# Lower one-hots that add their tile's base in the comparison

## Chip, cores and metric

The kernel runs on one core of one Trainium2 chip. The metric is the time of one execution on the device, in microseconds; less is better.

## What is computed

Two graph networks run one after the other over the same graph of 6250 nodes and 106250 edges with 128 features a node, each with a residual and a layer norm ahead of it. The first has three layers, each of which averages its neighbours' features, that is, a sum over the edges by their target:

```python
for i in range(N_LAYERS):
    xp = jax.nn.relu(x @ lin_w[i].T + lin_b[i])
    msg = xp[src]
    agg = jax.ops.segment_sum(msg, dst, num_segments=n) / cnt
    h = agg @ linl_w[i].T + linl_b[i] + x @ linr_w[i].T
    if i != N_LAYERS - 1:
        h = _layernorm(jax.nn.relu(h), ln_g[i], ln_b[i])
    x = h
```

The second has a message for each edge and an update for each node; the change does not touch it. The edges come sorted by their target.

## The kernel before

**The adjacency as matmuls.** The kernel does not gather for the first network. It builds the matrix of edge counts between sources and targets once, in bf16, and multiplies features by it. Targets are taken in tiles of 8 (TW), two tiles a pair, 392 pairs (PAIRS). A block has 16 pairs (PB), 256 targets, and there are 25 blocks (NBK). The edges lie in columns of 128 (one edge a partition), sorted, so that a pair reads the few columns that its targets' edges fall into. The first three columns of each pair are handled in straight code; where a pair has more, a loop (`make_further`) runs over the extra columns.

**One-hots.** An edge from node s to node t contributes to the matrix as a product of two one-hots. The first, in `mov`, marks the source's tile and place within eight together with the target's place (lines 1220 and 1222, from `code` and `place`). The second, in `lo`, is 128 wide and marks the rest of source and target: `line` holds for each edge a number that, less the base of the tile (128 times the tile's number, from `base`), is the place to mark; any other number marks nothing. For the third column and for the second tile the comparison reads `iota` shifted by 128, so that one base serves both tiles of the pair. In the kernel before, GpSimd makes the difference for three columns at a time, `rel = line - base` (line 490, `place_pair`), and DVE compares `iota` with a column of `rel` (line 1208, `make_lo`), three instructions a pair, one of 256 and two of 128 elements. `make_further` makes its own differences on DVE (line 1244), signals `ext_rel` and waits for it.

**Order.** Every engine runs its own program. `run_steps` goes over the blocks of the three layers, two blocks in a turn of its loop. In the first layer each step of DVE makes the one-hots of the next block's 16 pairs (`make_hot`) with parts of the block before's layer norm between them (`measure`, `normalise`, `split_parts`). PE multiplies a pair's one-hots into ps_x or ps_b (`make_pair`, four matmuls of 400 columns, and two more for each extra round) and then sums nine pieces of the current block (`sum_tile`, ps_h), ACT copies the product into the ring. One-hots have four slots: DVE waits on `built` before it writes the slot of the pair four before; PE waits on `hot`. GpSimd's `place_pair` waits on `built` too, and DVE waits on `pooled` before line 1208. Every fourth pair, DVE, PE and GpSimd load the next four pairs' first and last columns into registers (line 333). Columns and tiles are thus register values: an instruction that reads `code[:, first + k]` needs its address worked out by the engine's sequencer just before it, one that reads a fixed column of `rel` does not. The other two layers read the finished matrix back from DRAM and make no one-hots.

On GpSimd's queue, `place_pair` stands behind the start's row splits and ahead of a transfer that waits for `rc_kept`, which comes in the second layer.

Of the kernel before, what the change touches and what calls it, by code (L numbers as in the profile page):

```python
# [8 lines left out]
P = 128  # L9
# [21 lines left out]
PAIRS = NPAD // (2 * TW)  # L31
# [24 lines left out]
def gnn_kernel(nc, x, src, dst, src_c, dst_c, dst_t, dst_g, dst_r, edge_attr, consts, codes, bases,  # L56
               mats, rows, cols, out):
    ctx = ExitStack()
    with ctx:
        def sb(name, shape, dt=F32):  # L60
            return ctx.enter_context(nc.sbuf_tensor(name, shape, dt))

        def sem(name):
            return ctx.enter_context(nc.semaphore(name))
# [56 lines left out]
        own_h = own[:, :].bitcast(BF16)  # L121
        lo = own_h[:, 0:4 * 512].rearrange("p (s c) -> p s c", s=4)
        mov = own_h[:, 4 * 512:4 * 512 + 12 * WIDE].rearrange("p (s k c) -> p s k c", s=4, k=3)
        rel = sb("rel", [P, 5, 4])
        ext = onehot[:, :, :, :].rearrange("p s k n -> p (s k n)").bitcast(BF16)
        ext_lo = ext[:, 0:256].rearrange("p (s c) -> p s c", s=2)
        ext_mov = ext[:, 256:256 + 2 * WIDE].rearrange("p (s c) -> p s c", s=2)
# [65 lines left out]
        xt_out = sem("xt_out")  # L193

        hot, built, evac = sem("hot"), sem("built"), sem("evac")
        pooled = sem("pooled")
        ext_hot, ext_used, ext_rel = sem("ext_hot"), sem("ext_used"), sem("ext_rel")
        left_sum, left_less, left_made = sem("left_sum"), sem("left_less"), sem("left_made")
        adj_out = [sem("adj_out0"), sem("adj_out1")]
        adj_in = [sem("adj_in0"), sem("adj_in1")]  # L200
# [266 lines left out]
        @block.gpsimd  # L467
        def _(pool):
            pool.sem_inc(m_relu, RING)
            pool.wait_ge(ends_made, 1)  # L470
            pool.dma_start(ends_dram.rearrange("r (g k) -> g r k", k=K), ends_f[:, :, :]).then_inc(ends_out, 16)
            pool.wait_ge(ends_out, 16)
            pool.dma_start(ends[:, :, 0:NC], ends_dram.rearrange("(o r) c -> o r c", o=1)).then_inc(ends_in, 16)
            pool.wait_ge(in_row, 16)
            split_rows(pool, slice(1, len(ROWS)), rows_split)
            pool.dma_start(dst_f[:, :].bitcast(I32), dst).then_inc(in_dst, 16)

            pairs = Pairs(pool, "pool")
            pool.wait_ge(in_con, 48)
            pool.wait_ge(spans, 2)  # L480

            def place_pair(pair, i):

                if i % 4 == 0:
                    pairs.load(pair)
                r = i % 4
                if not isinstance(pair, int) or pair >= 4:
                    pool.wait_ge(built, pair - 3)
                first = pairs.first(r)
                pool.tensor_tensor(rel[:, r, 0:3], line[:, bass.ds(first, 3)],  # L490
                                   base[:, bass.ds(pair * 2, 1)].broadcast_to([P, 3]), ALU.subtract) \
                    .then_inc(pooled, 1)

            def place_block(pair, n):
                for i in range(n):
                    place_pair(pair + i, i)

            place_block(0, PB)
            with nc.Fori(1, NBK - 1, engines=[pool.engine]) as b:
                place_block(b * PB, PB)  # L500
            place_block((NBK - 1) * PB, PAIRS - (NBK - 1) * PB)

            pool.wait_ge(rc_kept, 1)
            pool.dma_start(rc_dram, stage[0:NT, 0:P]).then_inc(rc_out, 16)
            pool.wait_ge(win_made, 1)
            pool.dma_start(win_dram, win_s[:, :]).then_inc(win_out, 16)
            pool.wait_ge(win_out, 16)
            pool.dma_start(win[:, :, 0:2], win_dram.rearrange("(o g) c -> o g c", o=1)).then_inc(win_in, 16)

            pool.wait_ge(summed_up, 3 * NBK - 1)  # L510
            pool.wait_ge(rc_out, 16)
            pool.dma_start(cnt, rc_dram.rearrange("t p -> (t p)").partition_broadcast(P)).then_inc(cnt_in, 16)  # L512
            pool.wait_ge(summed_up, 3 * NBK)
            pool.memset(agg, 0.0).then_inc(cleared, 1)
            pool.wait_ge(averaged, LAST.ended(LEAD))
            pool.wait_ge(tab_out, 16 * (NBK + 1))
            with pool.Fori(0, SUPER) as j:
                for s in range(RING):
                    pool.wait_ge(m_relu, j * RING + s + 1)
                    pool.wait_ge(idx_in[s], (j + 1) * 16)  # L520
                    pool.sem_inc(passed, 1)
                    for k in range(K):
                        pool.indirect_dma_start(  # L523
                            rows_g[:, s, k, :], None, table,
                            bass.IndirectOffsetOnAxis(ap=idx[:, s, k:k + 1], axis=0),
                        ).then_inc(gathered[s], 16)
# [519 lines left out]
        def _(dve):  # L1046
# [157 lines left out]
            pairs.load_over()  # L1204
            dve.wait_ge(in_mat, 32)

            def make_lo(to, shift, column, at):
                return dve.tensor_scalar(to, iota[:, shift:shift + to.shape[-1]], rel[:, at, column:column + 1], None,  # L1208
                                         ALU.is_equal)

            def make_hot(pair, i):

                if i % 4 == 0:
                    pairs.load(pair)
                r = i % 4
                if not isinstance(pair, int) or pair >= 4:
                    dve.wait_ge(built, pair - 3)
                first = pairs.first(r)
                for k in range(3):
                    dve.tensor_scalar(mov[:, r, k, 0:CODES], iota[:, :], code[:, bass.ds(first + k, 1)], None,  # L1220
                                      ALU.is_equal)
                dve.tensor_tensor(mov[:, r, :, CODES:WIDE],  # L1222
                                  con[:, C_IOTA:C_IOTA + TW].rearrange("p (a t) -> p a t", a=1)
                                  .broadcast_to([P, 3, TW]),
                                  place[:, bass.ds(first, 3)].rearrange("p (k a) -> p k a", a=1)
                                  .broadcast_to([P, 3, TW]), ALU.is_equal)
                dve.wait_ge(pooled, pair + 1)
                make_lo(lo[:, r, 0:P], 0, 0, r)
                make_lo(lo[:, r, P:3 * P], 0, 1, r)
                make_lo(lo[:, r, 3 * P:4 * P], P, 2, r).then_inc(hot, 1)  # L1230
                with dve.If(first + 2 < pairs.end(r)):  # L1231
                    with dve.Fori(first + 2, pairs.end(r)) as c:
                        make_further(c, pair * 2, 2)

            def make_further(c, t, n):
# [3 lines left out]
                for k in range(n):  # L1239
# [1 line left out]
                                      ALU.is_equal)  # L1241
                    dve.tensor_scalar(ext_mov[:, k, CODES:WIDE], con[:, C_IOTA:C_IOTA + TW],
                                      place[:, bass.ds(c + k, 1)], None, ALU.is_equal)
                    last = dve.tensor_scalar(rel[:, 4, k:k + 1], line[:, bass.ds(c + k, 1)],
                                             base[:, bass.ds(t + k, 1)], None, ALU.subtract)
                last.then_inc(ext_rel, 1)
                dve.wait_ge(ext_rel, e + 1)
                for k in range(n):
                    last = make_lo(ext_lo[:, k, :], 0, k, 4)
                last.then_inc(ext_hot, 1)  # L1250
                pairs.used()

# [283 lines left out]
```

## Time and profile before

| | |
|---|---|
| median of 3 runs | 3113.74 us (3107.38 to 3118.86) |
| profiled execution | 3102.56 us, its span 3100.8 us |
| PE busy | 2685.4 us (87%), granted clock 0.949 on average |
| DVE busy | 1479.8 us (48%) |
| ACT busy | 715.6 us (23%) |
| GpSimd busy | 1011.8 us (33%) |

Busy times are sums over the whole run and hide that its stages differ. The page's 40 slices, of 77.5 us each, show DVE at 70 to 80% in the first thirteen slices and at 10 to 40% behind them, and GpSimd at 10% in the first and above 70% in the last stage, where it issues gathers. PE is at 80 to 90% nearly everywhere. A line's row has the count, the busy time, the mean of one instruction, and the idle time of its engine just before such instructions with what ended it. "issue" there means that the profile shows nothing that the engine waited for. Neighbouring instructions of DVE overlap in the profile: the start of one to the start of the next is the time it costs, and that is less than its duration.

### The profile page before, as it was taken

Reading aid. Unit: us, or ns where it says so; the run is one execution under the profiler, and the core shown is the slowest. Engines: PE = TensorE matmul, PEld = TensorE weight load, DVE = VectorE, ACT = ScalarE, POOL = GpSimd, SP = SyncE. Lnnn points to the kernel's source line nnn. Section 1 sums busy time; section 2 is a strip of 40 time slices with the busy share of each in tenths; the row PEclk is TensorE's granted clock in tenths of the full one; section 3 lists DMA queues with packets and bytes.
Section 4 is the critical chain, followed back from the end, with each engine's and each line's share of the span. In section 5 each row is a group of like instructions: output and inputs, shape, how many; then the busy total and the mean of one; then the engine's idle time right before and its main releaser. Section 6 shows DMA issues by size and latency. Waiting matters only on the chain.

```text
span 3100.8 us, 76107 instructions
## 1 busy us (share of the span) xinstructions
PE 2685.4 (87%) x23636; PEld 2302.9 (74%) x23637; DVE 1479.8 (48%) x5163; ACT 715.6 (23%) x1057; POOL 1011.8 (33%) x1243
## 2 busy tenths in 40 slices
PE   2598888888898999999999999788888888888896
PEld 2366666666666899998999998677778777777785
DVE  8687787778887211211222222343444444444443
ACT  1243444344443111111111111111212121111121
POOL 2011111011110000000000000777777777777775
PEclk8799999999999999999999999898999999999998
DMA  3032222222222654554555555544545454545452
GB/s 123 19 133 91 91 93 101 101 114 91 91 93 98 226 193 179 204 197 163 198 202 203 202 199 170 162 138 152 155 149 156 137 164 149 154 144 154 149 165 79
DMA packets 160912, 448.15 MB, mean 145 GB/s; under 512 B 55725, under 2 KB 109627, under 8 KB 151258
## 3 DMA queue, kind: packets, MB, share of 16 engines
q1 hardware_dynamic: 120954, 381.69, 34.3%
q0 software_dynamic: 27008, 58.26, 7.0%
q10 hardware_dynamic: 12768, 6.42, 0.7%
q14 instruction: 147, 1.20, 0.1%
q8 instruction: 35, 0.57, 0.1%
HBM read 348.30 MB, written 97.98 MB: 144 GB/s over the span
## 4 chain that ended last, share of the span: by engine, by line
PE 43%; POOL 17%; DVE 16%; issue 14%; DVEq 5%; DMA 5%; ACT 1%; SPq 0%; POOLq 0%; ACTq 0%
PE ps_h L545 28%; POOL rows_g L523 17%; PE ps_t L545 4%; DVE own L1208 4%; DVE own L1220 4%; DMA rows_g<-table,idx 2%; DVEq L333 2%; DMA idx<-src 2%; PE ps_h L774 1%; PE ps_x L545 1%; PE ps_x L808 1%; PE ps_b L545 1%; DVEq L1231 1%; PE ps_b L808 1%; DVE own L1222 1%
## 5 line engine op out<-in xcount | busy, mean ns | idle before, releaser
L545 PE MATMUL ps_h<-ring,tab 128*128 128x256 bf16 (+1 forms) x11025 | 1284.2, 272 | 9.6 <-DMA ring<-adj_dram 6.9
L545 PEld LDWEIGHTS ps_h<-ring,tab 128*128 128x128 bf16 x11025 | 1065.7, 99 | 183.2 <-issue 8.7
L523 POOL DMA_INDIRECT rows_g<-table,idx x832 | 870.3, 1046 | 259.3 <-issue 246.3
L490 POOL TENSOR_TENSOR rel<-rows_g 128x3 f32 (+1 forms) x392 | 113.5, 290 | 838.5 <-PE ps_x L545 429.3
L1220 DVE TENSOR_SCALAR own<-iota,rows_g 128x392 bf16<-128x392 f16 x1176 | 306.0, 316 | 134.8 <-issue 100.4
L774 PE MATMUL ps_h<-onehot,tab 128*128 x2432 | 307.0, 286 | 8.0 <-DVE ring L1400 7.0
L774 PEld LDWEIGHTS ps_h<-onehot,tab 128*128 128x128 f32 x2432 | 298.2, 202 | 9.3 <-issue 9.1
L512 POOL DMA_DIRECT2D ring<-rc_dram x1 | 0.6, 579 | 880.9 <-PE ps_h L545 880.9
L545 PE MATMUL ps_x<-own 128*128 128x400 bf16 x784 | 178.2, 345 | 90.1 <-DVE own L1208 83.9
L987 ACT ACTIVATE tab<-ps_t 128x1024 f32<-128x1024 f32 x104 | 106.4, 1023 | 572.0 <-PE ps_t L790 572.0
L1208 DVE TENSOR_SCALAR own<-iota,rel 128x128 bf16<-128x128 f16 (+1 forms) x1176 | 237.5, 257 | 0.0
L910 ACT ACTIVATE ring<-ps_x 128x800 bf16<-128x800 f32 x196 | 164.1, 837 | 288.3 <-PE ps_x L545 288.3
L910 ACT ACTIVATE ring<-ps_b 128x800 bf16<-128x800 f32 x196 | 164.1, 837 | 198.6 <-PE ps_b L545 198.5
L1406 DVE SCALAR_TENSOR_TENSOR onehot<-con,dst_f 128x1024 f32 x152 | 194.3, 1278 | 12.7 <-issue 11.9
L1301 DVE SCALAR_TENSOR_TENSOR small<-ps_t,rc,small 128x128 f32<-128x128 f32 x147 | 44.9, 346 | 315.2 <-PE ps_t L545 297.5
L992 ACT ACTIVATE tab<-rows_g 128x1024 f32<-128x1024 f32 x104 | 109.8, 1056 | 338.2 <-DVE rows_g L1431 333.6
L808 PE MATMUL ps_b<-tab 128*128 x1848 | 135.8, 234 | 56.4 <-DVE tab L1422 54.9
L545 PE MATMUL ps_b<-own 128*128 128x400 bf16 x784 | 175.3, 341 | 9.5 <-DVE own L1208 9.2
L545 PEld LDWEIGHTS ps_x<-own 128*128 128x128 bf16 x784 | 71.0, 100 | 149.9 <-issue 68.0
L808 PE MATMUL ps_x<-tab 128*128 x1800 | 132.0, 229 | 57.5 <-DVE tab L1422 54.2
L808 PEld LDWEIGHTS ps_b<-tab 128*128 x1848 | 122.9, 105 | 67.0 <-issue 62.1
L808 PEld LDWEIGHTS ps_x<-tab 128*128 x1800 | 117.1, 103 | 71.5 <-issue 66.5
(181 smaller groups left out, 2528.7 us busy)
## 6 DMA issues: line engine op xcount, KB each, us to landing
ring<-adj_dram SPq DMA_DIRECT2D x48, 3136.0 KB, 10.2
adj_dram<-ring SPq DMA_DIRECT2D x24, 3136.0 KB, 9.9
tab<-edge_attr SPq DMA_DIRECT2D x104, 512.0 KB
tab<-dst_t SPq DMA_DIRECT2D x104, 512.0 KB
rows_g<-table,idx POOLq DMA_INDIRECT x832
small<-xt_dram SPq DMA_DIRECT2D x72, 128.0 KB, 2.2
xt_dram<-small SPq DMA_DIRECT2D x48, 128.0 KB, 1.7
ring<-x SPq DMA_DIRECT2D x7, 448.0 KB, 8.6
```

The costliest lines, as they stand in the source:

```text
L333: self.eng.load(self.r, span[0:1, bass.ds(pair, 4), :].rearrange("o t c -> o (t c)"))
L490: pool.tensor_tensor(rel[:, r, 0:3], line[:, bass.ds(first, 3)], base[:, bass.ds(pair * 2, 1)].broadcast_to([P, 3]), ALU.subtract) \
L523: pool.indirect_dma_start(rows_g[:, s, k, :], None, table, bass.IndirectOffsetOnAxis(ap=idx[:, s, k:k + 1], axis=0),).then_inc(gathered[s] ...
L545: return nc.tensor.matmul(at, lhs, rhs, start=start, stop=stop, skip_group_check=True)
L774: last = nc.tensor.matmul(ps_a[:, bass.ds(v % 2, 1), 0:P], rows_of(k), hs[:, :, k, :], start=(k == 0), stop=(k == K - 1))
L808: last = nc.tensor.matmul(acc[:, k * P:(k + 1) * P], onehot_t[:, bass.ds(q % 2, 1), k * P:(k + 1) * P], q_parts[:, part, bass.ds(n * P, P) ...
L910: nc.scalar.activation(ring[:, par, :, i * 2 * TW:(i + 1) * 2 * TW].rearrange("p s (k t) -> p s k t", k=2), got.rearrange("p k (s t) -> p ...
L987: nc.scalar.activation(eat, ps_t[:, :], ACT.Copy).then_inc(eat_made, 1)
L992: nc.scalar.activation(msg[s % 2], rows_g[:, s, :, :].rearrange("p k f -> p (k f)"), ACT.Relu) \
L1208: return dve.tensor_scalar(to, iota[:, shift:shift + to.shape[-1]], rel[:, at, column:column + 1], None, ALU.is_equal)
L1220: dve.tensor_scalar(mov[:, r, k, 0:CODES], iota[:, :], code[:, bass.ds(first + k, 1)], None, ALU.is_equal)
L1406: dve.scalar_tensor_tensor(onehot[:, bass.ds(v % 2, 1), :, :].rearrange("p s k n -> p (s k) n"), con[:, C_IOTA:C_IOTA + P].rearrange("p (a ...
```

## The change

The subtraction is folded into the comparison: `make_lo` becomes `(iota + base) == line`, with `base` and `line` as two numbers per partition of one DVE instruction, each at a column given by a register. GpSimd's `place_pair` with its loop and register loads, the buffer `rel`, the semaphores `pooled` and `ext_rel` and DVE's waits on them go. In `make_further` the two subtractions go with their wait, and the comparisons get the same two numbers.

```diff
-        rel = sb("rel", [P, 5, 4])
...
-            pairs = Pairs(pool, "pool")
-            pool.wait_ge(in_con, 48)
-            pool.wait_ge(spans, 2)
-
-            def place_pair(pair, i):
-
-                if i % 4 == 0:
-                    pairs.load(pair)
-                r = i % 4
-                if not isinstance(pair, int) or pair >= 4:
-                    pool.wait_ge(built, pair - 3)
-                first = pairs.first(r)
-                pool.tensor_tensor(rel[:, r, 0:3], line[:, bass.ds(first, 3)],
-                                   base[:, bass.ds(pair * 2, 1)].broadcast_to([P, 3]), ALU.subtract) \
-                    .then_inc(pooled, 1)
...
-            place_block(0, PB)
-            with nc.Fori(1, NBK - 1, engines=[pool.engine]) as b:
-                place_block(b * PB, PB)
-            place_block((NBK - 1) * PB, PAIRS - (NBK - 1) * PB)
...
-            def make_lo(to, shift, column, at):
-                return dve.tensor_scalar(to, iota[:, shift:shift + to.shape[-1]], rel[:, at, column:column + 1], None,
-                                         ALU.is_equal)
+            def make_lo(to, shift, t, c):
+
+                return dve.tensor_scalar(to, iota[:, shift:shift + to.shape[-1]], base[:, bass.ds(t, 1)],
+                                         line[:, bass.ds(c, 1)], ALU.add, ALU.is_equal)
...
-                dve.wait_ge(pooled, pair + 1)
-                make_lo(lo[:, r, 0:P], 0, 0, r)
-                make_lo(lo[:, r, P:3 * P], 0, 1, r)
-                make_lo(lo[:, r, 3 * P:4 * P], P, 2, r).then_inc(hot, 1)
+                make_lo(lo[:, r, 0:P], 0, pair * 2, first)
+                make_lo(lo[:, r, P:3 * P], 0, pair * 2, first + 1)
+                make_lo(lo[:, r, 3 * P:4 * P], P, pair * 2, first + 2).then_inc(hot, 1)
...
-                    last = dve.tensor_scalar(rel[:, 4, k:k + 1], line[:, bass.ds(c + k, 1)],
-                                             base[:, bass.ds(t + k, 1)], None, ALU.subtract)
-                last.then_inc(ext_rel, 1)
-                dve.wait_ge(ext_rel, e + 1)
-                for k in range(n):
-                    last = make_lo(ext_lo[:, k, :], 0, k, 4)
+                    last = make_lo(ext_lo[:, k, :], 0, t + k, c + k)
                 last.then_inc(ext_hot, 1)
```

## Rows read from the trace of the kernel before

**Rows 1.** One stretch: busy us (count) of PE, PEld, DVE, ACT, POOL; PEclk, DMA
```profile
130.00:1000.00 870.00, 761.25 (x5639) 550.64 (x5640) 699.14 (x3585) 363.77 (x505) 111.56 (x388) 0.96 0.24 97
```

**Rows 2.** PE's longest wait, 100 to 1000 us: total us, times, longest
```profile
PE ps_x L545 <- DVE own L1208: 83.9, 47, 6.3
```

**Rows 3.** DVE by line: count, busy us, mean ns, idle us before, releasers
```profile
L1220 DVE TENSOR_SCALAR own<-iota,rows_g 128x392 bf16<-128x392 f16 x1176 | 306.0, 316 | 134.8 <-issue 100.4 <-PE ps_b L545 20.2 <-PE ps_x L545 11.3
```

**Rows 4.** Timeline of DVE, 420 to 431.5 us: start, length, what, idle before
```profile
420.14 0.60 DVE L1331 TENSOR_SCALAR small<-small,mv,rstd 128x128 f32<-128x128 f32 x2
421.09 0.79 DVE L1220 TENSOR_SCALAR own<-iota,rows_g 128x392 bf16<-128x392 f16 x3 [0.35 <-issue]
...
421.89 0.61 DVE L1208 TENSOR_SCALAR own<-iota,rel 128x128 bf16<-128x128 f16 x3
422.41 0.78 DVE L1220 TENSOR_SCALAR own<-iota,rows_g 128x392 bf16<-128x392 f16 x3
...
426.34 0.31 DVE L1240 TENSOR_SCALAR onehot<-iota,rows_g 128x392 bf16<-128x392 f16 x1
...
427.43 0.41 DVE L1208 TENSOR_SCALAR onehot<-iota,rel 128x128 bf16<-128x128 f16 x2
```

**Rows 5.** Chain of waits, 438 to 443.5 us: start, length, DVE's sequencer steps
```profile
439.31 0.06 DVEq L1220
...
439.57 0.04 DVEq L1227
...
439.83 0.13 DVEq L1231
...
441.34 0.13 DVEq L1231
...
442.56 0.12 DVEq L1231
```

**Rows 6.** Single lines: count, shortest/median/longest ns, first and last start us
```profile
L333 DVEq TENSOR_LOAD <-rows_g x98: 594/606/2080, 128.0 to 990.8; - x98
...
L1220 DVE TENSOR_SCALAR own<-iota,rows_g x1176: 305/316/344, 128.8 to 995.9; 128x392 bf16<-128x392 f16 x196
L1220 DVEq FUSED_REGOPS  x784: 57/57/78, 128.8 to 994.9; - x196
...
L1227 DVEq ALU_OP  x352: 40/45/45, 180.5 to 971.5; - x176
...
L1244 DVEq FUSED_REGOPS  x126: 57/99/117, 132.3 to 977.8; - x126
...
L1244 DVEq ALU_OP  x48: 45/45/45, 202.8 to 964.9; - x48
...
L1208 DVE TENSOR_SCALAR own<-iota,rel x1176: 236/249/285, 129.6 to 996.6; 128x128 bf16<-128x128 f16 x196
...
L1331 DVE TENSOR_SCALAR small<-small,mv,rstd x147: 337/345/2545, 199.1 to 1942.0; 128x128 f32<-128x128 f32 x147
```

**Rows 7.** GpSimd's subtraction by shape, columns as in rows 3
```profile
L490 POOL TENSOR_TENSOR rel<-rows_g 128x3 f32 x368 | 106.0, 288 | 710.6 <-PE ps_x L545 407.7 <-PE ps_b L545 303.0
```

**Rows 8.** DVE's lines by shape, columns as in rows 3
```profile
L1208 DVE TENSOR_SCALAR own<-iota,rel 128x128 bf16<-128x128 f16 x784 | 193.6, 247 | 0.0
...
L1208 DVE TENSOR_SCALAR own<-iota,rel 128x256 bf16<-128x256 f16 x392 | 109.1, 278 | 0.0
...
L1344 DVE TENSOR_SCALAR tab<-small 128x256 f32 x66 | 19.4, 294 | 9.6 <-DVE small L1343 1.7
...
L1344 DVE TENSOR_SCALAR tab<-small 128x128 bf16<-128x128 f32 x3 | 0.7, 226 | 0.1
```

**Rows 9.** Timelines of GpSimd and DVE, 1938.5 to 1945 us
```profile
1939.13 5.32 POOL L514 MEMSET ring<- 128x6272 f32 x1 [11.23 <-PE ps_h L545]
...
1941.78 0.16 DVE L1328 RECIPROCAL rstd<-std 128x1 f32<-128x1 f32 x1 [0.25 <-ACT std L930]
1941.98 2.54 DVE L1331 TENSOR_SCALAR small<-small,mv,rstd 128x128 f32<-128x128 f32 x1
```

More of the change, by code:

```diff
@@ L195, in gnn_kernel @@
         hot, built, evac = sem("hot"), sem("built"), sem("evac")
-        pooled = sem("pooled")
-        ext_hot, ext_used, ext_rel = sem("ext_hot"), sem("ext_used"), sem("ext_rel")
+        ext_hot, ext_used = sem("ext_hot"), sem("ext_used")
         left_sum, left_less, left_made = sem("left_sum"), sem("left_less"), sem("left_made")
@@ L476, in _ @@
             pool.dma_start(dst_f[:, :].bitcast(I32), dst).then_inc(in_dst, 16)
-            pairs = Pairs(pool, "pool")
-            pool.wait_ge(in_con, 48)
-            pool.wait_ge(spans, 2)
-            def place_pair(pair, i):
-                if i % 4 == 0:
-                    pairs.load(pair)
-                r = i % 4
-                if not isinstance(pair, int) or pair >= 4:
-                    pool.wait_ge(built, pair - 3)
-                first = pairs.first(r)
-                pool.tensor_tensor(rel[:, r, 0:3], line[:, bass.ds(first, 3)],
-                                   base[:, bass.ds(pair * 2, 1)].broadcast_to([P, 3]), ALU.subtract) \
-                    .then_inc(pooled, 1)
-            def place_block(pair, n):
-                for i in range(n):
-                    place_pair(pair + i, i)
-            place_block(0, PB)
-            with nc.Fori(1, NBK - 1, engines=[pool.engine]) as b:
-                place_block(b * PB, PB)
-            place_block((NBK - 1) * PB, PAIRS - (NBK - 1) * PB)
             pool.wait_ge(rc_kept, 1)
```

## Prediction

> **What bounds the kernel now.** I first read the busy times of the stretch in which the changed lines lie. All lower one-hots are made between about 130 and 1000 us [rows 1]: there PE is busy 761 us, DVE 699 us and GpSimd 112 us of 870; line 1208's last one starts at 996.6 [rows 6], and the 2100 us behind hold nothing of the change. So the whole effect is made in the first layer, where DVE turns 392 pairs of node tiles into one-hots and PE multiplies them.
>
> Next come the waits, to see which of PE and DVE ends last. Before ps_x alone PE waited 83.9 us, 47 times, for the one-hots of line 1208 [rows 2]. DVE, the other way, waited for PE to free a slot 20.2 + 11.3 = 32 us before line 1220, while the largest part of its idle time there, 100.4 us, is "issue", that is, nothing but its own instruction stream [rows 3]. So DVE sets the pace of this stage, and PE follows.
>
> Then the timeline of DVE, to see what a pair costs. A pair starts with line 1220 at 421.09 and the next at 422.41 [rows 4]: 1.32 us for three long one-hots, the short ones and three of line 1208. Line 1208 takes 0.52 us of it (421.89 to 422.41).
>
> Last the chain of waits and the rows of DVE's sequencer, which works out register addresses and waits ahead of the engine ("DVEq"). Successive branches of line 1231, one a pair, lie 1.22 us apart (441.34, 442.56) [rows 5]. So the sequencer needs 1.22 us a pair where the engine needs 1.31 to 1.32, and every four pairs it also loads registers, which takes 606 ns [rows 6]. At 421.09, behind such a load, the engine sat idle 0.35 us on "issue" [rows 4]. So four pairs take the engine 4 x 1.31 = 5.24 us and 0.35 of idling, 5.60 in all; the sequencer fills them with 4 x 1.22 = 4.88 and 0.72 for the load with its address and gaps. It is the later of the two. What the change asks of the sequencer is then as important as what it asks of the engine.
>
> **The change, part by part.**
>
> **GpSimd's subtraction** goes: 368 of the 392 are one shape of 288 ns, and they stood idle for PE in between [rows 7]. DVE's line 1208 never idled for them: its idle time is 0.0 [rows 8]. Nothing on GpSimd's queue moves up to any use: what follows are transfers that wait for a row of the second layer. So this saves nothing on the path. Its cover today is DVE's own work on the pair: with that gone there would be a wait, but the wait is removed too.
>
> **The second per-partition number on the engine.** Now line 1208 takes 247 ns for 128 elements and 278 for 256 [rows 8]: 31 ns for 128 more, four elements in a step of about 1 ns. No row shows a two-byte form with two such numbers. The nearest is line 1331, with two, on 128 four-byte elements: 345 ns [rows 4, 6]; line 1344, without any, takes 226 for 128 and 294 for 256 [rows 8], two elements a step. Line 1331 waited out the GpSimd memset (it took 2.54 us and ended when that did) [rows 9], while line 1328, begun under the same memset, took its usual 0.16. That line 1331 alone is held I read as the mark of a fast form: an inference, but a plain one-element form has no reason to differ from line 1328. So two numbers leave the fast form on and add a fixed price. Two of line 1331 take 0.60 us together, so the second starts 0.60 - 0.345 = 0.255 us after the first; two of line 1208 take 0.41, so 0.16 [rows 4]. Of the 0.095 between them 0.035 is the slower stream (68 against 31 ns for 128 elements [rows 8]), and 0.06 the second number. Three a pair: +0.19 us, a pair of 1.50 us. The bounds: nothing, if the number is free here, and, if two numbers drop the form to one element a step, about +0.10, +0.20 and +0.10, a pair of 1.71 us. A gain is excluded, as nothing is taken from these instructions. I take +0.19, by the row that was held up.
>
> The Trainium skill, page "VectorE: DVE Perf Modes", section "Mode 4×_2P — both tricks at once", says that the second operation runs in pipeline slices of its own, so that it costs no rate. That agrees with the memset's row; the page gives no price of a second number, and by it alone line 1208 would stay at 247 and 278 ns, which is the lower bound above.
>
> **The addresses.** Line 1208 reads fixed columns of rel today; after the change each of its three instructions reads base and line at columns held in registers, so the sequencer has to work out two addresses for each. Line 1220's step with one address takes 57 ns; line 1244, which also has two register columns, has steps of 57, 99 and 117 ns (least, median, most), and in 48 of 126 cases one of 45 ns more [rows 6]. From line 1220's step to line 1227's lie two steps with the instructions they serve, 0.26 us (439.31 to 439.57) [rows 5], so 0.13 each, and line 1227 to line 1231 is another 0.26 (439.57 to 439.83) with the 45 ns step, a copy and three bare instructions of line 1208 [rows 5, 6], so about 0.05 for each bare one. A step of 57 ns thus adds about 0.08 us and one of 99 about 0.12. Line 1227's own step (45 ns, about 0.08 with its gap), the count for the wait on GpSimd, goes. Per pair: least 3 x 0.08 - 0.08 = +0.16; middle 3 x 0.12 - 0.08 = +0.28, and I take 0.29, since a 45 ns step comes in now and then; most 3 x 0.20 = +0.60 (117 + 45 with gaps, nothing saved). Less than nothing is excluded, because three address steps replace one count.
>
> **The extra columns** (63 rounds of two): each loses two subtractions and a semaphore's round trip. A round now runs from 426.34 to 427.43 and through two of line 1208, 1.42 us [rows 4]; without the subtractions and the wait, and with two dearer line 1208, about 1.18. That is 63 x 0.24 = 15 us less.
>
> **The sum.** Four pairs: engine 4 x 1.50 = 6.00; sequencer 4 x (1.22 + 0.29) + 0.72 = 6.76. The sequencer stays the later one, so its price counts: 392 x 0.29 = 114 us. Less 15 for the extra columns. Of the 32 us in which DVE waited for PE I take 20 to be swallowed, since PE is then ahead more often. Net +79 us. The profiled execution ran 3102.6 us (span 3100.8), so 3182; it lies 11 us below the median of 3113.7, on which +79 gives 3193 us.
>
> Ends: least, engine 6.00 and sequencer 4 x 1.38 + 0.72 = 6.24, 0.64 us over 5.60, 98 times: 63 - 15 - 32 = +16, 3130 us. Most: 392 x 0.60 - 15 = +220, 3334 us.
>
> **The rivals.**
> - Hidden: the second number is free and the registers are shared so well that the sequencer stays near 1.25 us a pair. 392 x 0.03 = 12, less 15 and less some waits: 3100 to 3125 us. For it: the engine's fast form holds [rows 9]. Against it: the 57 ns steps for each single address of line 1220, which are not shared even there [rows 6]. 0.11.
> - One element a step: engine 4 x 1.71 = 6.84, level with the sequencer's 6.76, so that each waits for the other now and then, and with 0.3 us as now behind a load a group takes 7.1: 98 x (7.1 - 5.6) = 147, less 35, +112, 3226 us. It is inside my range, and would differ in the mean of the 256-element form: 480 ns or more instead of 340. 0.14.
> - Dear addresses, each with an extra step: 3290 us and up. 0.07.
> - Faster, by one mechanism: GpSimd's 392 subtractions hold what the fast DVE forms need, each for its 288 ns, and DVE is stretched by that much. Then 113 us come back, the net is 79 - 113 = -34, 3080 us; it decides once more than (79 + 16) / 392 = 0.24 us of each subtraction lay on DVE. For it: line 1331 held up by the memset [rows 9]. Against it: line 1220's 1176 instructions go from 305 to 344 ns, median 316 [rows 6], so none lost over 28 ns; 392 times that is 11 us. 0.04. The Trainium skill, page "SBUF — State Buffer", section "Who interferes with whom", has this as a rule: the pair of ports is shared by DVE's two-port forms and GpSimd, and the later one "fully blocks". By that the whole 113 us could come back; the trace agrees for the memset (2.54 us instead of 345 ns) and shows next to nothing of it here.
>
> **How the numbers follow.** Forecast with its own spread, 3135 to 3290 us: 0.64; one element a step, in the same span: 0.14; dearer 0.07; hidden 0.11; faster 0.04. The likeliest time is 3193 us. The range 3135 to 3290 holds 0.78. A measurement tells half a per cent, some 16 us, from no change: slower by more has 0.64 + 0.14 + 0.07 = 0.85, within it 0.11, faster 0.04.
>
> **What would show it.** After the change the 128- and 256-element forms of line 1208 (now line 1183 or so) should take about 310 and 340 ns. The sequencer should show three address steps for each pair there, branches of a pair 1.45 to 1.55 us apart, and idle time on "issue" before line 1220's counterpart should rise well above 100 us. The last pair, now at 996.6 us [rows 6], should end near 1075. Waits of PE for the one-hots should rise by tens of us. The 2100 us behind should not change. I am wrong if a pair stays at 1.32 us, or if PE's waits for DVE do not grow.

## The result, and the profile after

The changed kernel takes 3116.62 us (median of 20 runs, 3104.04 to 3122.26), the kernel before 3100.65 us (20 runs, 3092.68 to 3118.86): a ratio of 1.0047, interval 1.0036 to 1.0058. It is slower, by 16 us and not by 79, and lies below the range that I gave (3135 to 3290).

The changed lines have new numbers: line 1208 is now 1184, 1220 is 1196, 1222 is 1198, 1240 and 1242 are 1215 and 1217, 1331 is 1301, and PE's helper 545 is 520. First the stretches, in the columns of [rows 1]: the stage of the one-hots and all that lies behind it.

```profile
130.00:1000.00 870.00, 745.94 (x5459) 528.92 (x5460) 744.57 (x3383) 356.01 (x493) 0.00 (x0) 0.96 0.23 93
1000.00:3110.00 2110.00, 1893.38 (x17928) 1725.90 (x17925) 705.46 (x1409) 343.97 (x541) 870.12 (x837) 0.96 0.51 169
```

GpSimd is idle in the stage, DVE is busy 745 us where it was 699, and PE gets through less in the same 870 us: 5459 matmuls for 5639. Below are DVE's two lines from 130 to 1050 us, with line 1184's shapes apart (columns as in [rows 3, 8]).

```profile
L1196 DVE TENSOR_SCALAR own<-iota,rows_g 128x392 bf16<-128x392 f16 x1173 | 306.1, 317 | 104.7 <-issue 76.4 <-PE ps_b L520 17.6 <-PE ps_x L520 7.9
L1184 DVE TENSOR_SCALAR own<-iota,rows_g 128x128 bf16<-128x128 f16 x784 | 240.9, 307 | 0.0
L1184 DVE TENSOR_SCALAR own<-iota,rows_g 128x256 bf16<-128x256 f16 x392 | 133.2, 340 | 0.0
```

Both shapes are 60 to 62 ns longer than in [rows 8], as forecast. But the idle time on "issue" before line 1196 did not rise from the 100.4 us of [rows 3]; it fell to 76.4. That one row contradicts the prediction, and the experiments start from it. Line 1184 by itself, in the columns of [rows 6]:

```profile
L1184 DVEq FUSED_REGOPS  x1566: 53/57/105, 129.4 to 1023.9; - x196
L1184 DVE TENSOR_SCALAR own<-iota,rows_g x1176: 301/309/348, 129.7 to 1024.8; 128x128 bf16<-128x128 f16 x196
```

DVE's sequencer has 1566 address steps here: 126 are for the extra columns and 1440 for the 392 pairs, four or three a pair, the first of them mostly 99 ns and the others 57. The last pair's one-hots start at 1024.8 us, 28 us after the 996.6 of before [rows 6]. PE's wait for them up to 1090 us, beside [rows 2] (which stays at 83.9 us up to there):

```profile
PE ps_x L520 <- DVE own L1184: 111.2, 79, 6.5
```

The pace of a pair, in the columns of [rows 4], and further down an extra round, from 401.04 to 402.22:

```profile
428.60 0.79 DVE L1196 TENSOR_SCALAR own<-iota,rows_g 128x392 bf16<-128x392 f16 x3 [0.32 <-PE ps_b L520]
...
430.10 0.78 DVE L1196 TENSOR_SCALAR own<-iota,rows_g 128x392 bf16<-128x392 f16 x3
...
431.60 0.79 DVE L1196 TENSOR_SCALAR own<-iota,rows_g 128x392 bf16<-128x392 f16 x3
...
401.04 0.31 DVE L1215 TENSOR_SCALAR onehot<-iota,rows_g 128x392 bf16<-128x392 f16 x1
...
402.22 0.78 DVE L1196 TENSOR_SCALAR own<-iota,rows_g 128x392 bf16<-128x392 f16 x3
```

A pair takes 1.50 us, an extra round 1.18 us: both are the prediction's figures. So these parts cost what they were said to cost, and something else gave about 50 us back.

**Where it was given back.** DVE's loop over the first layer's steps takes two blocks in a turn. Going through DVE's timeline for idle times of over 1 us, ten rows stand out in the kernel before, some 72 us apart, one at each turn of that loop. This is one of them, with the pair behind it:

```profile
403.81 0.78 DVE L1220 TENSOR_SCALAR own<-iota,rows_g 128x392 bf16<-128x392 f16 x3 [5.06 <-issue]
...
407.56 0.78 DVE L1220 TENSOR_SCALAR own<-iota,rows_g 128x392 bf16<-128x392 f16 x3 [2.35 <-PE ps_x L545]
```

The same turn after the change:

```profile
411.27 0.78 DVE L1196 TENSOR_SCALAR own<-iota,rows_g 128x392 bf16<-128x392 f16 x3 [2.86 <-issue]
...
412.84 0.78 DVE L1196 TENSOR_SCALAR own<-iota,rows_g 128x392 bf16<-128x392 f16 x3
```

Over the ten turns the first idle time sums to 49 us before (4.2 to 5.2 each) and to 24 after (2.0 to 3.0 each); the second, one pair later, to 20 us before (1.0 to 3.2, at eight of the turns) and to nothing after. That is 45 us. (One more idle time of 5 to 7 us comes where the loop is left, 5.70 us at 1013.33 after the change and 7.01 in b28_moved below; it does not tell the versions apart.) The second is put down to PE in this row; in six of the eight it is "issue" too, so I count all of it to DVE's own instruction stream. In the rows of the DMA queues (packets, MB, share) the one of the two instruction queues that changes with DVE's program differs. Before:

```profile
q14 instruction: 147, 1.20, 0.1%
```

After:

```profile
q14 instruction: 137, 1.11, 0.1%
```

Ten pieces fewer for ten turns. A piece is 1.20 MB / 147 = 8.2 KB. The change took instructions out of DVE's program and put others in, and so, counted in the built programs, the loop's first and last instruction lie elsewhere in the stream, 30 and 26 instructions further on.

### The profile page after: what moved, and what is told of

Its sections match the earlier page's. It is cut to its first block, busy times and chain, and to the rows that moved or that the text cites. A ratio compares the mean times of both kernels' runs of the same rounds, so it can differ in the third digit from the quotient of the medians.

```text
span 3113.8 us, 75561 instructions
## 1 busy us (share of the span) xinstructions
PE 2685.1 (86%) x23636; PEld 2294.2 (74%) x23637; DVE 1538.2 (49%) x5037; ACT 716.3 (23%) x1057; POOL 890.4 (29%) x850
## 4 chain that ended last, share of the span: by engine, by line
PE 40%; DVE 16%; issue 14%; POOL 14%; DMA 7%; DVEq 7%; ACT 1%; SPq 0%; POOLq 0%; ACTq 0%
PE ps_h L520 27%; POOL rows_g L498 14%; DVE own L1184 4%; DMA rows_g<-table,idx 4%; PE ps_t L520 4%; DVE own L1196 3%; DMA idx<-src 2%; DVEq L332 2%; DVEq L1184 2%; PE ps_b L783 1%; DVE own L1198 1%; PE ps_x L783 1%; PE ps_h L749 1%; DVE rows_g L1401 1%; PE ps_b L520 1%
## 5 line engine op out<-in xcount | busy, mean ns | idle before, releaser
L1184 DVE TENSOR_SCALAR own<-iota,rows_g 128x128 bf16<-128x128 f16 (+1 forms) x1176 | 308.4, 318 | 0.0
L520 PE MATMUL ps_x<-own 128*128 128x400 bf16 x784 | 178.8, 346 | 113.0 <-DVE own L1184 111.2
L783 PEld LDWEIGHTS ps_b<-tab 128*128 x1848 | 126.4, 107 | 73.0 <-issue 68.4
```

Source lines behind the costliest of these rows:

```text
L520: return nc.tensor.matmul(at, lhs, rhs, start=start, stop=stop, skip_group_check=True)
L783: last = nc.tensor.matmul(acc[:, k * P:(k + 1) * P], onehot_t[:, bass.ds(q % 2, 1), k * P:(k + 1) * P], q_parts[:, part, bass.ds(n * P, P) ...
```

## Experiments

Theory A: at an equal place of the loop the change costs nearly what was forecast, and some 50 us came back because DVE's loop was moved in the instruction stream. Its rivals: GpSimd's subtraction had held DVE up, and its going gave the time back; or the change is simply cheaper than its terms. Each expectation has its own letters and numbers for its theories. All ratios are to the kernel before as it ran beside the experiment; its medians lay between 3097.9 and 3105.4 us, so a difference of two ratios is good to some 6 to 12 us.

To move the loop without changing what runs, instructions are put into a branch that is never taken, ahead of the loop (in make_left, entered only where a pair has columns left over, of which there are none):

```diff
                 with dve.If(0 < pairs.is_over()):
+                    if s.like == 0:
+                        for _ in range(28):
+                            dve.sem_inc(passed, 1)
```

**b28_moved: the kernel before, its loop moved by 28.** Counted over DVE's program, this puts the loop within two instructions of where the change put it.

> The kernel before with 28 instructions put into a branch of DVE's program that is never taken, ahead of its loop over the first layer. Nothing more is executed; DVE's loop only lies as far into its program as it does in the changed kernel (within 2 instructions). Theory A (the place of the loop): in the kernel before DVE stood idle 5.06 us before line 1220 at the loop's turn (403.81 us) and 2.35 us again one pair later; in the changed kernel 2.86 us (411.27 us) and nothing a pair later, some 4.5 us less at each of 11 turns, because the loop's two ends moved by 26 to 30 instructions. Then this kernel loses the same stalls: 40 to 50 us faster than before, ratio 0.984 to 0.988. Theory B (a slower DVE leaves its instruction stream time to arrive) and theory C (GpSimd's own loop stood in the way): same as before, ratio 0.998 to 1.002.

Measured: 3049.41 us, ratio 0.9833 (0.9817 to 0.9849). Nothing that runs was changed, and the kernel became 51 us faster. A turn in its timeline, and lines 1220 and 1208 from 130 to 1050 us in the columns of [rows 3, 8]:

```profile
387.71 0.78 DVE L1220 TENSOR_SCALAR own<-iota,rows_g 128x392 bf16<-128x392 f16 x3 [1.94 <-issue]
389.03 0.79 DVE L1220 TENSOR_SCALAR own<-iota,rows_g 128x392 bf16<-128x392 f16 x3
```

```profile
L1220 DVE TENSOR_SCALAR own<-iota,rows_g 128x392 bf16<-128x392 f16 x1170 | 305.4, 318 | 102.7 <-issue 64.7 <-PE ps_b L545 26.1 <-PE ps_x L545 9.2
...
L1208 DVE TENSOR_SCALAR own<-iota,rel 128x128 bf16<-128x128 f16 x782 | 195.5, 250 | 0.0
...
L1208 DVE TENSOR_SCALAR own<-iota,rel 128x256 bf16<-128x256 f16 x391 | 109.7, 281 | 0.0
```

The 5.06 us are 1.94, and the next pair follows 1.32 us later. In the profiled executions the last pair starts 42 us earlier than in before (954.6, not 996.6). The other 7 us come between it and the end of the first network, where GpSimd's memset starts ([rows 9]): 935.4 us in b28_moved, 942.5 in before. It is 942.8 in b128_moved and 944.5 in b_ext_end87, but 935.8 in a100_moved_back below, so the cause of these 7 us stays open.

**a100_moved_back: the changed kernel, its loop moved by 100.** The same edit with range(100), which brings the loop's ends to within two instructions of where they were before, modulo 128.

> The changed kernel with 100 instructions in the same branch that is never taken, which moves DVE's loop forward by 100 and so, counted in steps of 128, back to where it lay in the kernel before (within 2). Theory A: the stalls of the kernel before return, about 4.5 us at each of 11 turns: 45 to 50 us slower than the changed kernel, ratio to before 1.018 to 1.022. Theories B and C: as the changed kernel, ratio 1.003 to 1.006.

Measured: 3165.79 us, ratio 1.0206 (1.0186 to 1.0226). The stalls of before are back:

```profile
422.92 0.79 DVE L1196 TENSOR_SCALAR own<-iota,rows_g 128x392 bf16<-128x392 f16 x3 [5.22 <-issue]
...
427.34 0.79 DVE L1196 TENSOR_SCALAR own<-iota,rows_g 128x392 bf16<-128x392 f16 x3 [2.84 <-issue]
```

So the change costs 1.0206 at the loop's old place and 1.0047 / 0.9833 = 1.0218 at its new one: 64 to 67 us. The places agree within two instructions, not exactly, and the idle times at the ten turns still differ, by 4 us between b28_moved and after and by 8 between before and a100_moved_back.

**a64_moved: the changed kernel, moved by 64.**

> The changed kernel with 64 instructions in the branch never taken: its loop lies half a step of 128 further. Theory A gives no sign, but a time that differs from the changed kernel, ratio to before anywhere from 0.990 to 1.020, with the difference in the idle time at the turns of the loop. Theories B and C: as the changed kernel, 1.003 to 1.006.

Measured: 3121.71 us, ratio 1.0069 (1.0049 to 1.0089), as after; its turns idle 1.8 to 2.2 us. Not every move hurts: it is the place that counts.

**b128_moved: the kernel before, moved by 128,** one whole piece of 8.2 KB if an instruction takes 64 bytes of it.

> The kernel before with 128 unexecuted instructions ahead of the loop, where b28_moved had 28. Theory (what the loop's turn costs goes by the loop's place within the 8 KB pieces, 128 instructions, in which the instruction stream is fetched): moved by one whole piece, the loop lies as in before, the stalls at its turns are back, 3095 to 3110 us, ratio 0.997 to 1.003. Rival (any move of the loop, or its distance from the program's start, takes the stalls away): as b28_moved, ratio 0.982 to 0.986.

Measured: 3098.67 us, ratio 0.9997 (0.9982 to 1.0011). 28 instructions take 51 us away, 128 take nothing:

```profile
400.24 0.79 DVE L1220 TENSOR_SCALAR own<-iota,rows_g 128x392 bf16<-128x392 f16 x3 [5.04 <-issue]
...
404.00 0.78 DVE L1220 TENSOR_SCALAR own<-iota,rows_g 128x392 bf16<-128x392 f16 x3 [2.37 <-PE ps_x L545]
```

The rows are those of before, shifted by 3.6 us. In this one test, what the turn costs repeats after 128 instructions.

**a_pool_kept: the changed kernel, with GpSimd's subtraction still running** into a buffer that nothing reads.

```diff
+                pool.tensor_tensor(rel[:, r, 0:3], line[:, bass.ds(first, 3)],
+                                   base[:, bass.ds(pair * 2, 1)].broadcast_to([P, 3]), ALU.subtract) \
+                    .then_inc(pooled, 1)
...
+            pool.wait_ge(pooled, PAIRS)
             pool.wait_ge(rc_kept, 1)
```

> The changed kernel with GpSimd's subtraction left running in its loop, with its register loads; nobody reads the result and nobody waits for it but GpSimd itself. DVE's program is that of the changed kernel, instruction for instruction. Theory A: as the changed kernel, ratio to before 1.003 to 1.008. Theory C: the stalls return, ratio 1.015 or more. A rival of the prediction, that GpSimd's subtractions stretch DVE's fast forms, would show as longer means of lines 1184 and 1196 (309 and 317 ns in the changed kernel) and a ratio above 1.01.

Measured: 3119.4 us, ratio 1.0062 (1.0042 to 1.0083), as after. DVE's lines in it, then the same lines in a64_moved, where GpSimd makes no subtraction:

```profile
L1212 DVE TENSOR_SCALAR own<-iota,rows_g 128x128 bf16<-128x128 f16 x779 | 242.5, 311 | 0.0
...
L1212 DVE TENSOR_SCALAR own<-iota,rows_g 128x256 bf16<-128x256 f16 x389 | 134.2, 345 | 0.0
```

```profile
L1184 DVE TENSOR_SCALAR own<-iota,rows_g 128x128 bf16<-128x128 f16 x784 | 245.0, 312 | 0.0
L1184 DVE TENSOR_SCALAR own<-iota,rows_g 128x256 bf16<-128x256 f16 x392 | 135.3, 345 | 7.2 <-issue 6.2
```

The lines are 4 and 5 ns longer than after the change, but they are as long in a64_moved without any subtraction: no cost of the 392 subtractions to DVE is visible. This rival falls.

**b_two: the second number alone,** on top of b28_moved: a static column of zeros is added in the main comparisons (the extra columns keep one number), GpSimd still subtracts.

```diff
-                return dve.tensor_scalar(to, iota[:, shift:shift + to.shape[-1]], rel[:, at, column:column + 1], None,
-                                         ALU.is_equal)
...
+                return dve.tensor_scalar(to, iota[:, shift:shift + to.shape[-1]], con[:, C_IOTA:C_IOTA + 1],
+                                         rel[:, at, column:column + 1], ALU.add, ALU.is_equal)
```

> The kernel before with the 28 unexecuted instructions ahead of the loop (so the loop lies as in b28_moved, 3049 us, ratio 0.983) and a second, static per-partition number in the main lower one-hots: the constant column that holds 0, added before the comparison. No address changes, GpSimd still subtracts, the extra columns are as before. It prices the second number alone. Theory (both terms of the prediction are right, and each counts at equal place): the three instructions cost 0.06 us more each, so the engine needs 1.50 us a pair where the sequencer offers one every 1.22 and 0.72 more per four pairs; a group of four goes from 5.60 to about 6.0 us, at most 98 x 0.4 = 39 us: 3075 to 3090 us, ratio 0.992 to 0.997, line 1211's two shapes at 305 to 345 ns. Rival (only the sequencer's steps count, the engine's time hides in its waits): as b28_moved, ratio 0.982 to 0.985. Rival (the second number is all of the change's cost): 3110 to 3120 us, ratio 1.003 to 1.006.

Measured: 3093.45 us, ratio 0.9961 (0.9945 to 0.9977), that is 0.0128 or 40 us over b28_moved.

```profile
L1223 DVE TENSOR_SCALAR own<-iota,rows_g 128x392 bf16<-128x392 f16 x1173 | 305.5, 317 | 80.2 <-issue 59.5 <-PE ps_b L545 16.7 <-PE ps_x L545 3.8
...
L1211 DVE TENSOR_SCALAR own<-iota,con,rel 128x128 bf16<-128x128 f16 x782 | 241.0, 308 | 0.0
...
L1211 DVE TENSOR_SCALAR own<-iota,con,rel 128x256 bf16<-128x256 f16 x391 | 133.3, 341 | 0.0
```

The instructions are as long as in the change (both tables from 130 to 1050 us); the idle time before line 1223 is 22 us shorter than in b28_moved, since the engine is now busy while the sequencer works. That 22 is what the longer instructions got back of their 69 us (241.0 + 133.3 against 195.5 + 109.7 in b28_moved).

**b_addr: the addresses alone,** loop placed as in b28_moved: one number, read at a register's column.

```diff
-                make_lo(lo[:, r, 0:P], 0, 0, r)
+                make_line(lo[:, r, 0:P], 0, first)
```

> The kernel before with the main lower one-hots reading one number each straight from the table at a register's address, with no base (the output is left wrong: the tile's base is missing in the lower one-hots); GpSimd still subtracts and is still waited for, the extra columns are as before, and unexecuted instructions put the loop's start and end at the same place modulo 128 instructions as in b28_moved. It prices the address steps alone (three of the change's four a pair). Theory (the sequencer's 0.29 us a pair, three quarters of it here or nearly all): 1.22 to about 1.45 to 1.5 us a pair, a group from 5.60 to 6.5 to 6.7 us less what its waits swallow: +40 to +65 us over b28_moved, 3090 to 3115 us, ratio 0.996 to 1.004; instructions stay at 247 and 278 ns. Rival (the second number is all): as b28_moved, 0.982 to 0.985.

Measured: 3143.57 us, ratio 1.0117 (1.0083 to 1.0152): 0.0284 or 88 us over b28_moved, more than expected.

```profile
L1224 DVE TENSOR_SCALAR own<-iota,rows_g 128x392 bf16<-128x392 f16 x1173 | 308.0, 318 | 138.5 <-issue 98.6 <-PE ps_b L545 21.2 <-PE ps_x L545 5.4
...
L1212 DVE TENSOR_SCALAR own<-iota,rows_g 128x128 bf16<-128x128 f16 x783 | 195.4, 250 | 0.9
```

The instructions are as short as before, and "issue" rises from 64.7 to 98.6 us. Some 9 of the 88 us lie at the ten turns, which idle 2.3 to 3.4 us here. The sequencer's own records show the rest. For the pairs with neither a load nor an extra round nor a part of the layer norm between them, the median from one branch of a pair to the next is 1.22 us in b28_moved and in b_two, 1.50 in b_addr and 1.56 after the change. So three address steps of 57 ns each (1176 in all) lengthen the sequencer's pair by 0.28 us. The change has three or four, one of them longer, and loses the count for GpSimd's wait.

**b_main: the main one-hots alone,** with GpSimd's subtraction gone and the extra columns as before.

> The change in the main lower one-hots alone (GpSimd's subtraction goes), with the extra columns' path as before, and unexecuted instructions putting the loop's start at the place of b28_moved and its end at that of a64_moved. Theory (the two terms and the extra columns add up): b28_moved plus 67 for the whole change plus the 10 to 20 that the extra columns gave back: 3125 to 3140 us, ratio 1.008 to 1.013. Rival (the extra columns gave nothing): as after, 1.004 to 1.006.

Measured: 3137.68 us, ratio 1.0097 (1.0061 to 1.0132), 0.0264 or 82 us over b28_moved. The addresses cost 88 us (79 without the turns), the second number 40, both together 82: they do not add up but lie beside each other, and within the noise the dearer one counts.

**b_ext: the extra columns alone,** loop placed well.

```diff
-                    last = dve.tensor_scalar(rel[:, 4, k:k + 1], line[:, bass.ds(c + k, 1)],
-                                             base[:, bass.ds(t + k, 1)], None, ALU.subtract)
-                last.then_inc(ext_rel, 1)
-                dve.wait_ge(ext_rel, e + 1)
-                for k in range(n):
-                    last = make_lo(ext_lo[:, k, :], 0, k, 4)
+                    last = make_both(ext_lo[:, k, :], 0, t + k, c + k)
```

> The kernel before with only the extra columns' one-hots (make_further) adding the base in the comparison; the main one-hots, GpSimd and its wait are as before, and unexecuted instructions put the loop's start at the same place modulo 128 as in b28_moved and its end as in a64_moved. Theory (the extra columns' round loses one instruction, one semaphore and 0.24 us, 126 times, of which about half lies on the path that sets the end): 10 to 20 us under b28_moved's 3049: 3030 to 3040 us, ratio 0.977 to 0.980. Rival (nothing gained there): as b28_moved, 0.982 to 0.985. Rival (this new place of the loop's end is a bad one): 1.5 us or more idle at each turn before line 1220, ratio over 0.99.

Measured: 3028.63 us, ratio 0.9752 (0.972 to 0.9785), 0.0081 or 25 us under b28_moved, somewhat more than expected but with an interval that reaches the expected range. Its turns idle 1.8 to 1.9 us. This part of the change is a gain, and with the loop's place it beats both kernels.

**b_ext_start27 and b_ext_end87: which end of the loop counts.** The same kernel with 28 and with 90 instructions fewer ahead of the loop.

> b_ext with 28 unexecuted instructions fewer ahead of the loop: the loop's start lies where it lay in before (27 modulo 128), its end at 21, which is near none of the places seen so far. Theory 1 (the start's place decides): the stalls at the turns come back, some 2.3 us or more at each of 11 turns, +25 to +55 us over b_ext: 3055 to 3085 us, ratio 0.984 to 0.993. Theory 2 (the end's place decides): as b_ext, ratio 0.972 to 0.979.

Measured: 3038.71 us, ratio 0.981 (0.979 to 0.983): 18 us over b_ext by the ratios (10 by the medians) and between the two expectations. Its turns idle 1.8 to 1.9 us as in b_ext, though q14 has 137 pieces as against b_ext's 127. What it loses in the profiled executions lies elsewhere: 2 us ahead of the first pair, 0.7 us more in each turn, 4 where the loop is left and 5 in the second network.

> b_ext with 90 unexecuted instructions fewer ahead of the loop: the loop's end lies where it lay in a100_moved_back (87 modulo 128; 89 in before), its start at 93. Theory 2 (the end's place decides): the stalls come back, 3055 to 3085 us, ratio 0.984 to 0.993. Theory 1 (the start's place decides): as b_ext, ratio 0.972 to 0.979, unless 93 is a bad place as well.

Measured: 3076.77 us, ratio 0.9939 (0.9917 to 0.9961), 58 us over b_ext by the ratios (48 by the medians), with the turn's stall back and the one a pair later not:

```profile
392.58 0.79 DVE L1224 TENSOR_SCALAR own<-iota,rows_g 128x392 bf16<-128x392 f16 x3 [5.07 <-issue]
...
393.89 0.79 DVE L1224 TENSOR_SCALAR own<-iota,rows_g 128x392 bf16<-128x392 f16 x3
```

All places together, counted in DVE's instructions modulo 128, with the idle time at each of the ten turns and, after "and", the one that follows a pair later at most of them:

| kernel | loop's start, end | idle at a turn, us | ratio |
|---|---|---|---|
| before, b128_moved | 27, 89 | 3.9 to 5.2 and 1.0 to 3.2 | 1, 0.9997 |
| a100_moved_back | 29, 87 | 5.0 to 5.3 and 1.7 to 3.0 | 1.0206 |
| b_ext_end87 | 93, 87 | 3.9 to 5.3 | 0.9939 |
| after, a_pool_kept | 57, 115 | 2.0 to 3.0 | 1.0047, 1.0062 |
| a64_moved | 121, 51 | 1.8 to 2.2 | 1.0069 |
| b28_moved | 55, 117 | 1.9 to 2.3 | 0.9833 |
| b_two | 55, 117 | 1.8 to 2.2 | 0.9961 |
| b_addr | 55, 117 | 2.3 to 3.4 | 1.0117 |
| b_main | 55, 53 | 1.8 to 2.5 | 1.0097 |
| b_ext | 55, 49 | 1.8 to 1.9 | 0.9752 |
| b_ext_start27 | 27, 21 | 1.8 to 1.9 | 0.981 |
| b_pre (below) | 119, 17 | 1.8 to 1.9 | 0.9681 |

The stall of 5 us was seen with an end at 87 to 89, whatever the start, and with no other end. The one a pair later was seen only where the start was at 27 or 29 besides. Why these places are bad, and where exactly a bad stretch begins, stays open: the trace shows that pieces are fetched, not which instruction waits for which, and the number of pieces does not settle it (b_ext_start27 has as many as b28_moved).

**b_pre: the opposite of the change.** If address steps are what a pair pays for, taking some away must gain. On top of b_ext, GpSimd also copies each pair's three code numbers into fixed columns beside the differences, and DVE reads them there.

```diff
-                    pool.wait_ge(built, pair - 3)
+                    pool.wait_ge(hot, pair - 3)
                 first = pairs.first(r)
+                pool.tensor_copy(rel[:, r, 4:7], code[:, bass.ds(first, 3)])
...
+                dve.wait_ge(pooled, pair + 1)
                 for k in range(3):
-                    dve.tensor_scalar(mov[:, r, k, 0:CODES], iota[:, :], code[:, bass.ds(first + k, 1)], None,
+                    dve.tensor_scalar(mov[:, r, k, 0:CODES], iota[:, :], rel[:, r, 4 + k:5 + k], None,
```

> The opposite of the change, on top of b_ext: GpSimd does more, copying each pair's three code numbers into the fixed columns beside its three differences (two instructions a pair, waiting for VectorE's last use of the slot and not for TensorE's), so that VectorE's three code one-hots read fixed columns and only the place numbers still need a register's address. Theory (address steps in VectorE's sequencer are what a pair pays for): three steps, some 0.3 us, less a pair; pairs go from 1.22 plus load to the engine's 1.31 alone, a group from 5.6 to at most 5.3 us, 98 x 0.3 = 30 us at most: 3000 to 3020 us, ratio 0.966 to 0.973, 'issue' before the code one-hots under 40 us. Rival (the waits for TensorE swallow it): as b_ext, ratio 0.973 to 0.978. Rival (GpSimd's two instructions come late, or the loop's new place, 119 and 17 modulo 128, is a bad one): over 0.98.

Measured: 2998.68 us, ratio 0.9681 (0.9661 to 0.9701), 0.0071 or 22 us under b_ext (30 by the medians). The line of the code one-hots from 130 to 1050 us, then (from 130 to 1000 us) GpSimd's copy and its subtraction:

```profile
L1226 DVE TENSOR_SCALAR own<-iota,rel 128x392 bf16<-128x392 f16 x1174 | 304.0, 313 | 55.5 <-PE ps_b L546 21.3 <-issue 13.5 <-PE ps_x L546 11.2
```

```profile
L490 POOL COPY rel<-rows_g 128x3 f32 x388 | 158.9, 409 | 517.5 <-DVE own L1209 515.6 <-issue 1.8
L491 POOL TENSOR_TENSOR rel<-rows_g 128x3 f32 (+1 forms) x388 | 95.4, 246 | 6.4 <-issue 0.3
```

"issue" is down to 13.5 us and PE is the larger part of what is left: DVE's sequencer, at 0.96 us from branch to branch, no longer sets the pace. GpSimd has twice the instructions of before in this stage and still stands idle most of it. This is the fastest version of the study.

## Why the prediction was wrong

Step by step, as the prediction put them:

- **DVE sets the pace of this stage, and all happens before 1000 us:** right. b28_moved and after differ by 70 us in the start of the last pair (954.6 and 1024.8) and still by 70 at the end of the first network (1890.0 and 1959.6). In the span it is 62, since the second network, which the change does not touch, took 1161.6 and 1154.3 us; over all runs it took 1154 to 1166.
- **GpSimd's subtraction saves nothing:** right, by a_pool_kept. The rival of a faster kernel by its ports falls too. The Trainium skill, page "SBUF — State Buffer", section "Who interferes with whom", makes the shared ports an exclusive lock; nothing of it is visible here (311 and 345 ns with the subtractions, 312 and 345 in a64_moved without).
- **The second number, +0.06 us each and the fast form kept:** right: 307 and 340 ns, and a pair of 1.50 us. "One element a step" would have shown 480 ns or more by the prediction's own working.
- **The addresses, +0.29 us a pair:** right in size, not in its make-up. I expected three dear steps (99 ns); one of 99 and two or three of 57 came, probably since the first instruction's base address serves the other two. The sequencer's pair went from 1.22 to 1.56 us, where the prediction had 1.51 and the engine holds a pair at 1.50.
- **The later of engine and sequencer counts, not their sum:** right: b_two 40 us, b_addr 88, b_main 82, not 128. The forecast for the main part was 114 less the 20 that waits swallow, 94 us.
- **The extra columns, -15 us:** 1.18 us a round, as worked out; b_ext gives -25 us, the way from b_main to after -0.0050, that is -15.
- **The net, +79 us:** at an equal place of the loop 64 to 67 us. The sum was 12 to 15 us too large, which by itself would have left the time inside the range.
- **The step that failed is one that is missing:** the sum has no term for the loop's turn, so the stalls there were taken as unchanged. The prediction explains "issue" by the register loads, 0.35 us behind each. But 98 loads at 0.35 us make 34 of the 100.4 us of [rows 3]; what the other 66 were I did not ask. The ten rows at the loop's turns, 49 us together, and six of those a pair later, 15 us, would have answered. They hang on where the loop's instructions lie, and an edit that adds or removes instructions ahead of or inside the loop moves it. Here the loop's end went from 89 to 115, and 45 us (by the rows) to 51 us (b28_moved) went with the stalls.

The Trainium skill, page "Runtime: NRT & Kernel Launch", section "Instruction fetch mechanics", says that a taken branch to a target outside the fetched window stalls until the target has been fetched. The idle times at the loop's turn agree in kind (1.8 us or more at each), but the rule does not tell the places with 5.1 us from those with 1.9, and no run shows which fetch the branch waits for. The same section gives blocks of 16 KiB; the queue's rows here give 8.2 KB (1.20 MB in 147 packets), and b128_moved repeats the time at 128 instructions; the measurement decides.

**The marks I named.** The instructions' lengths, the pair's 1.50 us and PE's growing waits (83.9 to 111.2 us, from 68.4 in b28_moved) came as said. The branches came 1.56 us apart (median) and not 1.45 to 1.55, in three or four steps and not three. The last pair came at 1024.8 and not near 1075, which is the missing 50 us. The stretch behind the last pair was to stay as it was; it shrank from 2104 to 2089 us, 8 us of it in the first network, as in b28_moved, and 7 in the second network, which varies by more than that from run to run. "issue well above 100 us" was a wrong mark even at an equal place: it rose from 64.7 (b28_moved) to 76.4 us only. With instructions that are longer by as much as the sequencer takes longer, the sequencer's price shows as busy time of the engine; as idle time it shows only where the instructions stay short, as in b_addr (98.6 us).

## What to carry to other kernels

Before costing an edit in a loop, account for all of an engine's idle time on "issue": what recurs once a turn comes from the loop's turn, and hangs on where its instructions lie, which any edit moves. Compare two versions of such a loop at more than one place (unexecuted instructions move it at no cost) before a difference of one or two per cent is put down to the edit. And where the sequencer sets an engine's pace, an instruction's fixed columns are worth keeping: a small copy on an idle engine that spares register addresses gained 22 us here, where folding that engine's work in lost 64 to 67, the gain in the extra columns already counted.

## What the runs showed of the hardware

- 28 instructions that are never executed changed the time by 1.7% (3100.6 to 3049.4 us), 128 by nothing (0.9997): in that test, what a loop's turn costs in DVE's instruction stream repeated after 128 instructions, and the stream is fetched in pieces of 8.2 KB (1.20 MB in 147). A bad place cost up to 5.1 - 1.9 = 3.2 us at the turn and another 1.0 to 3.2 us one pair later, although the loop is written with a hint for its back edge.
- A second per-partition number in a two-byte comparison costs 58 to 62 ns an instruction (247 to 307 ns for 128 elements and 278 to 340 for 256 by the change, 250 to 308 and 281 to 341 by b_two) and does not change its rate: 33 ns for 128 elements more, 31 before.
- Three register addresses more lengthen DVE's sequencer from 1.22 to 1.50 us a pair (b28_moved, b_addr), 0.09 us each, although each step is listed with 57 ns. Over 392 pairs 88 us of it reached the time, 9 of them at the loop's turns.
